# Router scores made inside the time mix, a shorter routing chain, and W2's fold moved to later stages

### Which function is being tuned?

```python
def _timemix(x, ...):                      # layer 0, first half
    xn = (x - mean) * rsqrt(var + 1e-5) * ln_scale + ln_bias
    ...                                    # k, v, r: three products of mixed xn
    _, wkvT = jax.lax.scan(step, init, (kT, vT))
    return x + einsum('bth,hd->btd', r * wkv, Wo)

def _L0_ffn_ref(hidden_states, router_w, ..., sh_gate_w):
    h = hidden_states.reshape(-1, 256)
    logits = h @ router_w.T                             # 16 experts
    probs = softmax(logits)
    top_vals, top_idx = jax.lax.top_k(probs, 4)
    top_vals = top_vals / maximum(top_vals.sum(-1, keepdims=True), 1e-9)
    comb = zeros((N, E)).at[arange(N)[:, None], top_idx].add(top_vals)
    ...                                                 # y: each expert's gated network, width 176
    routed = einsum('enh,ne->nh', y, comb)
    shared = silu(h @ sh_gate) * (h @ sh_up) @ sh_down  # width 704
    return routed + sigmoid(h @ sh_gate_w) * shared

def _L1_ffn_ref(x, W1, W2, W3):
    hidden = fwht(silu(x @ W1.T) * (x @ W3.T))          # 1024 wide
    return hidden @ W2.T

x = layernorm(x + time_mix(x)); x = layernorm(x + ffn0(x))
x = layernorm(x + attention(x)); x = layernorm(x + ffn1(x))
```

### What was edited?

The normalised output of a group stays in `res`, from where a DMA stores it into `k.x`; PE turns it in F32, ScalarE copies the turned half into the `gate` tile, PE multiplies it in F32 with the router's columns, and ScalarE keeps the 17 scores of each token in `k.logit`. This trails the loop by two groups; after the loop come the last scores. The last low half of y is made ahead of POOL's last four weight parts. The router stage keeps only the chain: the top four are found on the scores themselves, not on the softmax; the softmax's sum is left out, since the four chosen shares are divided by their own sum; some copies go to ScalarE and POOL; the four slots of a token come out of one top-eight search instead of four rounds of select and sum. W2's additions are put ahead of the shared expert's scatters on POOL, its products and halves ahead of the experts.

```diff
 time_mix_stage, SyncE
+            def keep_x(i):
+                wait(sp, e_sca, i, "out")
+                sp.dma_start(k.x[:, bass.ds(i * (GROUP * H), GROUP * H)],
+                             res[:, :, :].rearrange("p t h -> p (t h)")).then_inc(x_kept, 16)
...
+                if keep:
+                    keep_x(i - 1)
 time_mix_stage, GpSimd
+            def body(i, front=True, second=True, end=True, score=True):
                 if end:
                     split_y(i - 1)
                 for n in range(4):
                     weights(i, n)
                 if front:
                     split(i + 1)
+                else:
+                    split_y(i)
                 for n in range(4, PARTS):
                     weights(i, n)
...
-            split_y(GROUPS - 1)
 time_mix_stage, TensorE
+            def turn_out(i, receptance):
+                wait(pe, e_sca, i, "out")
+                wait(pe, s_sca, receptance, "gate")
+                for m in range(KT):
+                    for t in range(GROUP):
+                        last = nc.tensor.transpose(ps[:, 6 + m, t * P:(t + 1) * P],
+                                                   res[:, t, m * P:(m + 1) * P], k.ident[:, :])
+                last.then_inc(t_pen.sem, 1)
+
+            def logits(i):
+                wait(pe, t_sca, i, "outT")
+                for t in range(GROUP):
+                    for m in range(KT):
+                        last = nc.tensor.matmul(ps[:, 6, t * W:(t + 1) * W],
+                                                gate[:, m * GTOK + t * P:m * GTOK + (t + 1) * P], router[:, m, :],
+                                                start=m == 0, stop=m == KT - 1)
+                last.then_inc(s_pen.sem, 1)
...
                 if front:
                     turn(i + 1)
+                if score:
+                    logits(i - 2)
+                    wait(pe, s_sca_kept, i - 2, "kept")
                 project(i, "r")
...
                     project(i + 1, "k")
                     project(i + 1, "v")
+                if end:
+                    turn_out(i - 1, i)
 time_mix_stage, ScalarE
-                normalise(i, 1, e_vec, e_sca, lambda t: xs(i, t), lambda t: res[:, t, :])
+                normalise(i, 1, e_vec, e_sca, lambda t: res[:, t, :], lambda t: res[:, t, :])
...
+            def copy_out(i, group):
+                wait(act, t_pen, i, "outT")
+                wait(act, b_vec, group, "gated")
+                for m in range(KT):
+                    last = nc.scalar.activation(halves(gate)[m], ps[:, 6 + m, :], ACT.Copy)
+                last.then_inc(t_sca.sem, 1)
+
+            def keep_logits(i):
+                wait(act, s_pen, i, "logit")
+                nc.scalar.activation(k.logit[:, bass.ds(i * (GROUP * W), GROUP * W)], ps[:, 6, 0:GROUP * W], ACT.Copy)\
+                    .then_inc(s_sca_kept.sem, 1)
...
+                    if score and name == "c2":
+                        keep_logits(i - 2)
...
                 round_y(i)
+                if end:
+                    copy_out(i - 1, i)
 time_mix_stage, VectorE (end_sum)
-                wait(dve, e_sca, i - 1, "out")
+                wait(dve, t_pen, i - 1, "outT")
+                dve.wait_ge(x_kept, 16 * i + 16)
 router_stage, VectorE: the scoring loop goes; in the chain
+            link(largest(scores))
+            step(nc.vector.tensor_tensor(prob[:, :, :], scores, per_expert(eight[:, :, 0]), ALU.subtract))
...
-            for j in range(TOPK):
-                link(nc.vector.scalar_tensor_tensor(out=picked[:, :, :], in0=order[:, :, :], scalar=float(j + 1),
-                                                    in1=meta[:, :, 1:1 + E], op0=ALU.is_equal, op1=ALU.mult))
-                link(nc.vector.tensor_reduce(slot_f[:, :, j], picked[:, :, :], AX_X, ALU.add))
-            link(nc.vector.tensor_copy(k.slot[:, 0:TILES, :], slot_f[:, :, :]))
+            link(nc.vector.scalar_tensor_tensor(out=picked[:, :, :], in0=place[:, :, :].rearrange("p e t -> p t e"),
+                                                scalar=1.0, in1=chosen[:, :, :], op0=ALU.add, op1=ALU.mult))
+            link(largest(picked))
+            nc.vector.tensor_scalar_add(k.slot[:, 0:TILES, :], eight[:, :, 0:TOPK], -1.0)
 feed_forward_stage (shared expert), GpSimd; w2 and its matrix are loaded at this stage's start
+            def add_w2():
+                pool.wait_ge(w2_loaded, 32)
+                source, out = k.w2_in, k.w2_sum
+                for n, h in enumerate((1, 2, 4)):
...
+                    nc.gpsimd.tensor_tensor(b[0], a[0], a[1], ALU.add)
+                    nc.gpsimd.tensor_tensor(b[1], a[0], a[1], ALU.subtract).then_inc(w2_added, 1)
+                    pool.wait_ge(w2_added, n + 1)
+                    source, out = out, source
...
             if shared:
+                add_w2()
                 body(0)
 expert_stage, TensorE, ScalarE, VectorE
+            for b in range(W2_BANKS):
+                nc.tensor.matmul(ps[:, 4 + b, :], k.had, whole(k.w2_sum, b), start=True, stop=True)\
+                    .then_inc(w2_folded, 1)
...
+            pe.wait_ge(w2_lo, W2_BANKS)
             turn_hidden(0, 0)
...
+                nc.scalar.activation(whole(k.w2_hi, b), ps[:, 4 + b, :], ACT.Copy).then_inc(w2_hi, 1)
...
+                nc.vector.tensor_tensor(whole(k.w2_lo, b), ps[:, 4 + b, :], whole(k.w2_hi, b), ALU.subtract)\
+                    .then_inc(w2_lo, 1)
```

More of the change, by code:

```diff
@@ L172, in time_mix_stage @@
         b_pen = Steps(sem("back_tensor"), ["wo"])
+        t_pen, s_pen = Steps(sem("out_turned"), ["outT"]), Steps(sem("out_scored"), ["logit"])
+        t_sca, s_sca_kept = Steps(sem("out_scalar"), ["outT"]), Steps(sem("logit_scalar"), ["kept"])
+        W = E + 1
+        router = k.router[:, :].rearrange("p (m e) -> p m e", m=KT)
         f_pol = Steps(sem("front_pool"), ["lo"])
@@ L199, in groups @@
         def groups(eng, body):
-            body(0, end=False)
-            with eng.Fori(1, GROUPS - 2) as i:
+            body(0, end=False, score=False)
+            body(1, score=False)
+            with eng.Fori(2, GROUPS - 2) as i:
                 body(i)
@@ L289, in _ @@
             groups(pool, body)
-            split_y(GROUPS - 1)
         @block.tensor
         def _(pe):
-            for s in (f_turn, f_pen, b_pen):
+            for s in (f_turn, f_pen, b_pen, t_pen, s_pen):
                 s.start(pe)
@@ L354, in _ @@
             project(0, "v")
+            pe.wait_ge(router_copied, 1)
             groups(pe, body)
             output(GROUPS - 1)
+            logits(GROUPS - 2)
+            wait(pe, s_sca_kept, GROUPS - 2, "kept")
+            turn_out(GROUPS - 1, GROUPS - 1)
+            logits(GROUPS - 1)
         @block.scalar
         def _(act):
-            for s in (f_sca, s_sca, b_sca, e_sca):
+            for s in (f_sca, s_sca, b_sca, e_sca, t_sca, s_sca_kept):
                 s.start(act)
@@ L432, in round_y, with body @@
                     .then_inc(b_sca.sem, 1)
-            def body(i, front=True, second=True, end=True):
-                exponents(i)
+            def body(i, front=True, second=True, end=True, score=True):
+                exponents(i, score)
                 if front:
@@ L456, in _ @@
             act.wait_ge(raw_loaded, 16)
-            nc.scalar.activation(full[:, C_MIX:], raw[:, 3 * KT * H:], ACT.Copy).then_inc(tail_copied, 1)
+            nc.scalar.activation(full[:, C_MIX:], raw[:, 3 * KT * H:4 * KT * H], ACT.Copy).then_inc(tail_copied, 1)
+            nc.scalar.activation(k.router[:, :], raw[:, 4 * KT * H:], ACT.Copy).then_inc(router_copied, 1)
             act.wait_ge(scaled, 1)
@@ L627, in sem @@
             return ctx.enter_context(nc.semaphore("rt_" + name))
[L629 to L640, removed]
+        W = E + 1
+        logit = k.logit[:, :].rearrange("p (t e) -> p t e", e=W)
+        spare_hi, spare_lo = spare(k.l1_hi), spare(k.l1_lo)
+        eight = sb("eight", [P, TILES, 8])
+        prob, above, passed_over, chosen, share, picked = (
+            spare_hi(TILES, E) for _ in range(6))
+        level, order, restart = (sb(n, [P, TILES, W]) for n in ("level", "order", "restart"))
+        tot, rec, gate = (sb(n, [P, TILES]) for n in ("tot", "rec", "gate"))
+        upto, place, further, restart_tiles = (spare_lo(E, TILES) for _ in range(4))
+        first_of, tiles_of, tiles_to = (sb(n, [P, E]) for n in ("first_of", "tiles_of", "tiles_to"))
         begun = sb("begun", [P, 2, E])
         expert_f = sb("expert_f", [P, 2])
-        need = sb("need", [P, TILES])
-        slot_f = sb("slot_f", [P, TILES, TOPK])
         consts = sb("consts", [P, C_ROUTE - SLOTS_READ])
@@ L655, in router_stage @@
[L655 to L663, removed]
@@ L664, in router_stage @@
-        chain, exps, masked = sem("vector_chain"), sem("exps"), sem("masked")
+        loaded, prepared, restarts, counted = sem("loaded"), sem("prepared"), sem("restarts"), sem("counted")
```

(155 more changed lines are left out.)

63 lines of the change are left out of this document (33 added, 30 removed).

### Where does the old version spend its time?

The page is one execution under the profiler, slowest core; times in us unless marked ns, Lnnn a source line. Parts: engine busy times, 40 slices in busy tenths (PEclk is TensorE's granted clock), DMA queues, the critical chain, the costliest instruction groups (busy, mean ns, idle before and its releaser), DMA issues. The chain is left out here.

```text
span 1718.9 us, 36258 instructions
## 1 busy us (share of the span) xinstructions
PE 1403.0 (82%) x10449; PEld 915.6 (53%) x10451; DVE 1111.2 (65%) x2630; ACT 790.5 (46%) x1578; POOL 886.4 (52%) x742
## 2 busy tenths in 40 slices
PE   4866753459999899999991588888798996999997
PEld 2433422337777677777770355555555563666664
DVE  6988881675655577777773676677666664455554
ACT  5766652325444355555551344443545442343443
POOL 2776762435555377888782166566575762000000
PEclk9987885579999999999995799999999997999999
DMA  8446462012323388888875300200000000000000
GB/s 259 145 141 216 140 199 72 0 38 105 108 104 114 114 140 145 142 142 142 142 133 175 104 2 2 75 1 1 2 1 2 1 1 1 11 16 12 15 22 25
DMA packets 100259, 137.74 MB, mean 80 GB/s; under 512 B 10705, under 2 KB 82769, under 8 KB 99793
## 3 DMA queue, kind: packets, MB, share of 16 engines
q1 hardware_dynamic: 73296, 98.81, 18.6%
q0 software_dynamic: 26880, 37.83, 12.5%
HBM read 59.42 MB, written 77.18 MB: 79 GB/s over the span
## 5 line engine op out<-in xcount | busy, mean ns | idle before, releaser
L1681 POOL TENSOR_TENSOR moe_lo<-moe_lo,moe_hi 128x512 f32<-128x512 f32 x192 | 252.7, 1332 | 184.0 <-ACT moe_lo L1876 182.1
L1357 POOL DMA_INDIRECT acc<-ex_y,ex_token x144 | 223.9, 1555 | 68.6 <-issue 46.8
L1876 ACT ACTIVATE moe_lo<-ps 128x512 f32<-128x512 f32 x192 | 114.3, 597 | 177.7 <-PE ps L1792 175.8
L1927 DVE TENSOR_REDUCE at_top<-ps 128x2 f32<-128x512 f32 (+1 forms) x204 | 130.5, 681 | 69.1 <-PE ps L1746 67.0
L1027 POOL DMA_INDIRECT slots<-sh_rows,sh_slot x128 | 124.3, 971 | 95.7 <-DVE sh_slot L1153 58.5
L1787 PE MATMUL ps<-at_q,moe_hi 128*128 128x512 f16 x384 | 118.9, 392 | 27.1 <-ACT moe_lo L1876 17.7
L113 PE MATMUL ps<-tm_xhi,l_hi 128*128 128x512 f16 x192 | 80.1, 417 | 60.6 <-POOL tm_xlo L261 55.7
L2121 POOL COPY ff_xc<-x 128x1024 f32 x9 | 10.3, 1141 | 219.6 <-PE ps L2134 210.3
L1382 ACT ACTIVATE ex_sil<-ps 128x176 f32<-128x176 f32 x146 | 46.3, 317 | 151.0 <-PE ps L115 150.0
L113 PE MATMUL ps<-ff_xhi,l_hi 128*128 128x512 f16 x256 | 98.0, 383 | 2.4 <-DVE ff_xlo L2215 2.4
L114 PE MATMUL ps<-ff_xhi,l_lo 128*128 128x512 f16 x256 | 98.0, 383 | 0.0
(11 more groups left out here) (305 smaller groups left out, 4476.6 us busy)
## 6 DMA issues: line engine op xcount, KB each, us to landing
ex_rows<-slots SPq DMA_DIRECT2D x150, 144.5 KB
slots<-x SPq DMA_DIRECT2D x72, 289.0 KB, 4.4
tm_wraw<-in_moe SPq DMA_DIRECT2D x64, 186.0 KB, 2.4
acc<-x SPq DMA_DIRECT2D x16, 512.0 KB, 5.5
moe_lo<-acc SPq DMA_DIRECT2D x8, 1024.0 KB, 6.9
acc<-x SPq DMA_DIRECT2D x35, 128.0 KB, 7.4
moe_hi<-acc SPq DMA_DIRECT2D x4, 1024.0 KB, 10.6
out<-x SPq DMA_DIRECT2D x8, 512.0 KB, 2.9
```

Source lines behind the costliest of these rows:

```text
L1357: nc.gpsimd.indirect_dma_start(k.d_acc[s % ACCS], bass.IndirectOffsetOnAxis(token[:, s:s + 1], 0), y[:, s % YRING, :], None, compute_op=AL ...
L1681: nc.gpsimd.tensor_tensor(pr[:, v % RING_P, :], ex[:, v % RING_E, :], bias[:, g, t - kt, :, :].rearrange("p r n -> p (r n)"), ALU.mult)\
L1876: nc.scalar.activation(ex[:, v % RING_E, :], ps[:, 3 + v % 2, :], ACT.Exp, scale=SCALE)\
L1927: nc.vector.tensor_reduce(top[:, t, g, r0:r0 + heads], ps[:, 1 + u % 2, :].rearrange("p (r n) -> p r n", r=heads), AX_X, ALU.max).then_inc ...
```

### What were the times without the change?

| what | value |
|---|---|
| median of three runs | 1718.93 us |
| profiled execution: its own time / its span | 1720.74 us / 1718.9 us |
| mean granted PE clock, profiled execution | 0.914 |
| PE busy | 1403.0 us (82%) |
| VectorE (DVE) busy | 1111.2 us (65%) |
| ScalarE (ACT) busy | 790.5 us (46%) |
| GpSimd (POOL) busy | 886.4 us (52%) |

### Did it help?

New time over old: 0.9748, so faster.

The kernel after takes 1675.89 us (median, 1675.58 to 1677.45), the kernel before 1719.1 us beside it: a ratio of 0.9748, 95% interval 0.9734 to 0.9762, so about 43 us less. The span of the profiled execution is 1675.2 us; the mean granted PE clock is 0.932 in place of 0.914. The higher mean does not explain the gain. Most of the rise comes from the scoring stretch that is gone (278.5 to 323 us before, granted 0.50, the lower of the clock's two levels, 1.2 GHz) and from the time mix's loop (60 to 258 us: 0.89 in place of 0.84), where the time stayed the same within 1.1 us. In the shared expert, the experts, the attention and the last network it is 0.98, 0.93, 0.95 and 0.95 before and 0.97, 0.94, 0.95 and 0.95 after.

What follows compares the result with a forecast made beforehand. It took the router stage as serial, and the time mix's loop as PE waiting for POOL, idle mainly for its weight DMA. 1718.9 - 62 (router 55, tail 7) + 6 + 4 + 8 = 1675 us, between 1658 and 1694.

Steps and rivals of the forecast that it cites:

- 8 us for what stays behind the loop: Behind the time mix's end: one normalisation, one turn, one copy and one scoring would remain, about 8 us.
- The chain: Router's counting chain: loses some 20 links of about 0.7 us and W2's additions and fold beside it; 22 us, from 40.7.
- The tail: End of the time mix: making the last ylo ahead of four weight parts that waited 8.0 us for DMA gives about 7 us.
- The loop: Time mix's loop: group stores join the same DMA queue and ScalarE waits for a turn per group; 8 us lost over eight groups.
- The cycle of 8 us in each group: Time mix's loop: ScalarE's wait for turned output and PE's for kept scores cost 8 us per group; 1722 us; slower 0.04.
- stall of the ring of rows: Shared expert: six additions, about 15 us, ahead of the first scatter stall the four-tile ring of rows by 6 us.
- The experts' start: Start of the experts: W2's fold, moved there, costs about 4 us.

### Why was the prediction right in its sum, and where its terms were wrong?

The forecast was 1675 us (1658 to 1694), measured were 1675.89 us. Direction and sum held; two of the terms were off by 4 and 7 us in opposite directions, and for one of them the mechanism was wrong too.

**The main cause: the scoring stage left the serial path.** Between the time mix's last VectorE row and the chain's first there were 44.5 us, now there are 9.5. With the new time mix alone, and the old chain and W2's fold left as they were, the kernel took 0.9833 of the time before (0.9806 to 0.9859), about 28.7 us of the whole 43. By the traces the scoring gives 35.0 us of it and the tail 6.0, of which the old chain took 7.0 back, as it no longer had the scoring rounds to hide the load of its constants and the start of W2's additions. The prediction's 8 us for what stays behind the loop were 9.5.

**The chain.** Forecast at 22 us, measured 21.2 in place of 40.7; 31 rows of VectorE in place of 49, and no additions of W2 beside them. That the additions matter was right: with them put back beside it the new chain took 29.9 us.

**The tail.** The last low half of y ahead of four weight parts was to give 7 us and gave 6.0. POOL starts it at 260.68 instead of 267.05 us. But the weight parts behind it now free the queue's last load later, the store of the group before is issued behind that load (at 266.4 us), and the last sum waits for the store: VectorE's row at 269.70 us shows 10.19 us of waiting with `DMA x<-tm_res` as the last to end. PE's last product had ended at 268.2 us, so the store's share is some 1.5 us.

**The loop: mis-sized, 8 us forecast, 1.1 measured.** The prediction charged the store in the DMA queue and ScalarE's wait for the turned output, "8 us over eight groups". That step failed in its size. In the traces PE's wait for POOL's low halves fell from 48.5 to 22.3 us between 60 and 258 us, and the scores lie in that hole. The cycle of 8 us in each group, which was named as the way to 1722 us, did not show. The loop was not free for any amount of work, though: with every turn made twice, 0.9 us more of PE in a group, the kernel kept its time (ratio 0.9736, against 0.9748), but its loop ended 2.1 us later, and the shared expert happened to lose 2.7 us less. In five traces with the new loop unchanged the last y came at 255.4 to 258.4 us, against 257.15 in the kernel before, so 1.1 us is within the noise and a bound more than a value.

**The shared expert: wrong mechanism, 6 us forecast as a stall of the ring of rows, 10.2 measured.** The step was "four tiles deep; I count 6 us of stall"; the loss is there, but not because scatters start late. With the additions taken out and POOL merely waiting until 22.2 us into the stage, the first sum came after 17.4 us, against 28.3 with the additions and 18.0 before the change. What costs is POOL adding while VectorE works: the copy of 128x33 took 2.31 us beside an addition of 2.52 us and 0.17 us without one, and PE waits for the copies of x behind such rows (8.0 us in all, no such wait before). The Trainium skill's page "SBUF — State Buffer", section "SBUF: two separate sides", says that VectorE and GpSimd share one pair of SBUF ports under an exclusive lock, and that of two instructions that need it the later one blocks until the other is through. The trace agrees: the copy starts at 312.36 us, 0.24 us behind the addition, and ends with it at 314.7 us. The prediction counted the additions' absence as a gain of the chain, and charged nothing for slowed VectorE rows in the stage to which they moved.

**The experts' start.** Forecast 4 us, measured 3.9: PE folds W2 for 5.37 us ahead of the first turn, part of it in time that it had waited for rows (4.9 us before). From the last scatter to the experts' first weight load it was 8.5 us before and is 12.4 now; with the new time mix alone, where the fold stays in the router stage, it was 8.9.

**What is left.** From the experts' first weight load to the end another 1.7 us were lost, made of 3.5 us lost in the attention stage (first to last projection of the queries 468.8 us before, 472.3 after), which the change does not touch, and 1.8 won in the stages beside it. With the new time mix alone the stage took 469.9 us, and in all five traces with the shorter chain and the fold at the experts 471.6 to 472.3. So some 2 of the 3.5 us go with these two; why stays open.

The whole: 35.0 + 19.6 + 6.0 = 60.6 us won, 1.1 + 10.2 + 3.9 + 1.7 = 16.9 lost, 43.7 between the two spans. The forecast had 62 us won and 18 lost. That the end came within 1 us is in part luck: 6.9 us too much for the loop stood against 4.2 too little for the shared expert, 1.4 too much of gain and 1.7 unforeseen.

### What carries over to other kernels?

A serial stage whose engines mostly wait for one another is worth moving into a loop that has a hole on the engine it needs; look for what the loop itself waits for (here PE for POOL, and POOL for its weight DMA), and size the new work against that wait. Read the loop's own end mark, too: a whole time can hide a change of some us in the loop behind a chance in a later stage. Moving GpSimd's elementwise work from beside one VectorE stage to beside another moves its cost along: here 8.7 us in the chain against 10.3 us in the shared expert. To know whether a late or a disturbing neighbour costs, replace it by a wait of the same length.

### What did the runs show of the hardware that was not expected?

While GpSimd added 128x1024 F32 elements (2.3 to 2.8 us each in the runs with the new chain), VectorE's copies, `TENSOR_SCALAR` and `TENSOR_TENSOR` rows between SBUF tiles waited for up to a whole addition, however small they were: a `TENSOR_SCALAR` of 128x32 took 2.31 us in place of 0.17. A `TENSOR_REDUCE` of 128x512 kept its 0.69 us in the middle of the additions (296.06 us in the run with the additions beside the chain), a `RECIPROCAL` of 128x32 its 0.35 us, and rows that read one operand out of PSUM kept theirs: in the shared expert the low half of x, 128x256, took 0.42 us between the slowed copies.

A second turn of the last group cost nothing. PE's turn took 3.58 us in place of 1.94, and its scores behind took 1.96 us in place of 3.59: over some 11 us around them the granted clock was 0.66 in place of 0.50. With a single turn the scores took 3.59 or 3.60 us in all five traces, so they ran faster only after the longer turn.
